# Two gathered weight products, M = (W0+I)(W1+I) - I, with counted waits in registers and M made between the halves

## The chip, the cores and the metric

The kernel runs on one core of a Trainium2 chip. The metric is the device time of one execution in microseconds; the kernel before takes 327.0 us, the median of 3 runs (326.79 to 327.22).

The names used below: PE is TensorE, which multiplies; DVE is VectorE, which adds; POOL is GpSimd, which here copies one matrix out of a table by an index; SP and ACT (SyncE and ScalarE) only issue DMAs here.

## The reference

For each of 64 batch entries there is an input of 128 channels by 2048 columns, in float32. Two channel mixes are applied in turn, each with a residual; the matrices are picked by two integer lists.

```python
W0 = L0_cond_weights[itok_B_0_30]   # one 128x128 matrix per batch entry, of 32
W1 = L1_cond_weights[itok_B_0_15]   # one 128x128 matrix per batch entry, of 16
x = x + einsum('bct,bcd->bdt', x, W0)
x = x + einsum('bct,bcd->bdt', x, W1)
```

In matrix form the output is (I + W1ᵀ)(I + W0ᵀ)x. Input and output are 67.1 MB each; the tables are 3.1 MB.

## The kernel before

**The algebra.** Both mixes become one: with M = W0(W1 + I) + W1, the output is x + Mᵀx. So each entry costs one small product (128x128 by 128x128), one addition that finishes M, one large product over 2048 columns, and one addition of x.

**Tiles.** The batch is cut into 16 groups of 4 entries. A group is one load (`L88`, 4096 KB) and one store (`L193`, 4096 KB); only the last group is stored entry by entry (`L197`, 4 stores of 1024 KB). The buffer `xs` holds 20 entries, which is 5 groups, and the result is written over the input in place. SP issues the loads: the two tables first (`L79`, `L81`), then five groups at once, and from the sixth on each load waits until the store that frees its slots has landed (`L87`). ACT issues the stores.

**One entry.** POOL waits for `m_done` (`L99`), reads the two indices into registers (`L100`, `L101`) and copies three matrices (`L105` to `L107`): W0 transposed into `aT`, W1 + I into `bi`, W1 into `bw`. PE multiplies `aT` and `bi` into `ps_ab` (`L123`); DVE adds `bw` to that, which gives `m` (`L166`). PE then does the product with x in two halves of 1024 columns (`L135`), each half being two matmuls of 512 columns; DVE adds each half to `xs` in place (`L173`). The small product and `m` of the next entry come ahead of the large product and the additions of this one, on PE and on DVE. `aT`, `bi`, `bw` and `m` are double buffers.

**Order.** The order on each engine is the order in which the program is written; the first group is written out, and the other 60 entries are a loop of 3 turns of 20. Waits compare a semaphore with a count: in the loop the count is worked out from the loop's register for each wait.

Of the kernel before, what the change touches and what calls it, by code (L numbers as in the profile page):

```python
# [4 lines left out]

def cond_resid_kernel(nc, x, idx, w, out):


# [27 lines left out]
    with ctx:  # L36
# [7 lines left out]
        w1_sb = sb("w1_sb", [C, S1, C])  # L44
        w1i_sb = sb("w1i_sb", [C, S1, C])
        w0T_sb = sb("w0T_sb", [C, S0, C])
        idx_sb = sb("idx_sb", [1, 2 * (BATCH + 1)], idx.dtype)
        ident = sb("ident", [C, C])
        aT = sb("aT", [C, 2, C])
        bi = sb("bi", [C, 2, C])  # L50
        bw = sb("bw", [C, 2, C])
        m = sb("m", [C, 2, C])
# [11 lines left out]
        ident_done = sem("ident_done")  # L64
        w1i_done = sem("w1i_done")
        picked = sem("picked")
        ab_done = sem("ab_done")
        m_done = sem("m_done")
        half_done = sem("half_done")
        half_added = sem("half_added")  # L70

# [18 lines left out]
        @block.gpsimd  # L90
        def _(pool):
            nc.gpsimd.memset(ident[:, :], 0.0).then_inc(ident_zero, 1)  # L92
            pool.wait_ge(ident_zero, 1)
            nc.gpsimd.affine_select(out=ident[:, :], in_=ident[:, :], compare_op=ALU.not_equal, fill=1.0, base=0,  # L94
                                    pattern=[[-1, C]], channel_multiplier=1).then_inc(ident_done, 1)

            def pick(b, k):

                pool.wait_ge(m_done, b + 1)  # L99
                i = pool.value_load(idx_sb[0:1, bass.ds(b, 1)], min_val=0, max_val=S0 - 1)  # L100
                j = pool.value_load(idx_sb[0:1, bass.ds(b + (BATCH + 1), 1)], min_val=0, max_val=S1 - 1)  # L101
                at = w0T_sb[:, bass.ds(i, 1), :].rearrange("c a d -> c (a d)")
                b1i = w1i_sb[:, bass.ds(j, 1), :].rearrange("c a d -> c (a d)")
                b1 = w1_sb[:, bass.ds(j, 1), :].rearrange("c a d -> c (a d)")
                nc.gpsimd.tensor_copy(aT[:, k, :], at).then_inc(picked, 1)  # L105
                nc.gpsimd.tensor_copy(bi[:, k, :], b1i).then_inc(picked, 1)  # L106
                nc.gpsimd.tensor_copy(bw[:, k, :], b1).then_inc(picked, 1)  # L107

            pool.wait_ge(idx_in, 16)
            pool.wait_ge(w1_in, 16)  # L110
            pool.wait_ge(w1i_done, 1)
            pool.wait_ge(w0_in, 16)
            with pool.Fori(0, BATCH // 2) as u:  # L113
                for k in range(2):
                    pick(u * 2 + k, k)
            pick(BATCH, 0)

        @block.tensor
        def _(pe):
            def product_ab(b, k):  # L120

                pe.wait_ge(picked, b * 3 + 3)
                nc.tensor.matmul(ps_ab[:, k % 2, 0:C], aT[:, k % 2, :], bi[:, k % 2, :],  # L123
                                 start=True, stop=True).then_inc(ab_done, 1)

            def product_x(b, s, loads):
                pe.wait_ge(m_done, b + 3)
                if s % GROUP == 0:
                    pe.wait_ge(x_in[s // GROUP], loads * 16)
                for h in range(2):  # L130

                    pe.wait_ge(half_added, b * 2 + (h + 1))
                    for n in range(2):
                        col = h * HALF + n * BANK
                        last = nc.tensor.matmul(ps_x[:, h, n * BANK:(n + 1) * BANK], m[:, s % 2, :],  # L135
                                                xs[:, s, col:col + BANK], start=True, stop=True)
                    last.then_inc(half_done, 1)

            pe.sem_inc(half_done, 2)
            product_ab(0, 0)  # L140
            for s in range(GROUP):
                product_ab(s + 1, s + 1)
                product_x(s, s, 1)
            with pe.Fori(0, TURNS) as t:
                for n in range(SLOTS):
                    s = (GROUP + n) % SLOTS
                    b = t * SLOTS + (GROUP + n)
                    product_ab(b + 1, s + 1)

                    product_x(b, s, t + (2 if s < GROUP else 1))  # L150

        @block.vector
        def _(dve):
            dve.sem_inc(half_added, 2)
            dve.sem_inc(m_done, 2)
            dve.wait_ge(ident_done, 1)
            dve.wait_ge(w1_in, 16)
            nc.vector.tensor_tensor(w1i_sb[:, :, :], w1_sb[:, :, :],  # L158
                                    ident[:, :].unsqueeze(1).to_broadcast([C, S1, C]),
                                    ALU.add).then_inc(w1i_done, 1)  # L160

            def make_m(b, k):


                dve.wait_ge(ab_done, b + 1)
                nc.vector.tensor_tensor(m[:, k % 2, :], ps_ab[:, k % 2, 0:C], bw[:, k % 2, :],  # L166
                                        ALU.add).then_inc(m_done, 1)

            def add_x(b, s):
                for h in range(2):  # L170
                    dve.wait_ge(half_done, b * 2 + (h + 3))
                    xh = xs[:, s, h * HALF:(h + 1) * HALF]
                    nc.vector.tensor_tensor(xh, ps_x[:, h, :], xh, ALU.add).then_inc(half_added, 1)  # L173

            make_m(0, 0)
            for s in range(GROUP):
                make_m(s + 1, s + 1)
                add_x(s, s)
            with dve.Fori(0, TURNS) as t:
                for n in range(SLOTS):  # L180
                    s = (GROUP + n) % SLOTS
                    b = t * SLOTS + (GROUP + n)
                    make_m(b + 1, s + 1)
                    add_x(b, s)

        @block.scalar
        def _(act):
            act.dma_start(idx_sb[:, :], idx.rearrange("r n -> (r n)").rearrange("(a n) -> a n", a=1)).then_inc(idx_in, 16)

            for g in range(NGROUPS - 1):  # L190
                s = g % GROUPS
                act.wait_ge(half_added, (g + 1) * 2 * GROUP + 2)
                act.dma_start(out[g, :, :], slots_of(s)).then_inc(x_out[s], 16)  # L193
            for n in range(GROUP):
                b = BATCH - GROUP + n
                act.wait_ge(half_added, 2 * b + 4)
                act.dma_start(out[NGROUPS - 1, :, n * T:(n + 1) * T],  # L197
                              xs[:, b % SLOTS, :]).then_inc(x_out_last, 16)
            for s in range(GROUPS):
                act.wait_ge(x_out[s], 16 * len(range(s, NGROUPS - 1, GROUPS)))  # L200
            act.wait_ge(x_out_last, 16 * GROUP)
# [23 lines left out]
```

## Time and profile before

| What | Value |
|---|---|
| Device time, 3 runs | 326.79, 327.00, 327.22 us |
| Profiled execution, its own time | 327.22 us |
| Span in that profile, first to last instruction | 325.2 us |
| Lies around the span | 327.22 - 325.2 = 2.0 us |
| Mean granted TensorE clock | 0.929 of full speed |
| PE / DVE / POOL busy | 255.1 / 172.0 / 50.4 us |
| Read from and written to HBM | 70.26 + 67.11 MB |

The page sums what every engine did over the span. A share of busy time does not say what bounds the kernel. One reads for that what every engine waited for, and in which stretch of the span. In the stretches (`from:to`, length, then busy time and count of PE, PE weight loads, DVE and POOL) the last three columns are the granted TensorE clock, the mean busy share of the 16 DMA engines, and the rate in GB/s. A short stretch can show a share above 1, since packets are counted where they start. In the timeline a row gives the start, the length, engine and line, and in brackets how long the engine had been idle before it and on whom it waited.

### The profile page before, as it was taken

What the parts mean: (1) busy time and instruction counts of PE and PEld (TensorE: products, weight loads), DVE (VectorE), ACT (ScalarE), POOL (GpSimd) and SP (SyncE); (2) the same over time, 40 slices, a digit from 0 to 9 for tenths busy, and PEclk for the clock granted to TensorE, in tenths of its full rate; (3) what the DMA queues carried; (4) which work ended last, traced back from release to release, by engine and by line L of the source; (5) the groups of instructions that cost most, each with busy time, mean ns of one, the idle gap of its engine ahead of it and who ended that gap; (6) DMA issues with size and microseconds to landing.
All of it is one profiled execution on the core that took longest, in us unless ns stands there. A gap on an engine that the chain in (4) does not pass through costs nothing.

```text
span 325.2 us, 3049 instructions
## 1 busy us (share of the span) xinstructions
PE 255.1 (78%) x642; PEld 119.2 (37%) x642; DVE 172.0 (53%) x194; POOL 50.4 (16%) x202
## 2 busy tenths in 40 slices
PE   0149999999999779795997949879694997949900
PEld 0124444444444334342443424334242443414400
DVE  2006777767677616575375735727475275734610
POOL 0110111212221101202011110101111011110000
PEclk9999999999999959998699998979999599977975
DMA  7999999999999999999999999999999999999994
GB/s 306 464 399 443 451 387 443 401 440 443 427 423 437 447 415 427 451 435 411 443 443 423 427 443 439 411 439 451 415 427 447 435 411 443 447 419 423 447 402 207
DMA packets 5333, 137.41 MB, mean 423 GB/s; under 512 B 593, under 2 KB 594, under 8 KB 594
## 3 DMA queue, kind: packets, MB, share of 16 engines
q1 hardware_dynamic: 2592, 70.26, 50.5%
q10 hardware_dynamic: 2738, 67.11, 47.9%
q8 instruction: 2, 0.03, 0.0%
q14 instruction: 1, 0.01, 0.0%
HBM read 70.26 MB, written 67.11 MB: 422 GB/s over the span
## 4 chain that ended last, share of the span: by engine, by line
DMA 52%; PE 38%; issue 2%; DVE 1%; POOLq 1%; POOL 0%; SPq 0%
PE ps_x L135 36%; DMA out<-xs 30%; DMA xs<-x 20%; DMA w0T_sb<-w 3%; PE ps_ab L123 2%; DVE xs L173 1%; POOLq L100 0%; POOLq L101 0%; POOL bw L107 0%; SPq L79 0%; DVE m L166 0%; POOL aT L105 0%; POOLq L113 0%; POOL bi L106 0%; POOLq L106 0%
## 5 line engine op out<-in xcount | busy, mean ns | idle before, releaser
L135 PE MATMUL ps_x<-xs,m 128*128 128x512 f32 x512 | 248.1, 630 | 39.1 <-DMA xs<-x 34.6
L173 DVE TENSOR_TENSOR xs<-ps_x,xs 128x1024 f32<-128x1024 f32 x128 | 156.7, 1224 | 124.4 <-PE ps_x L135 124.4
L135 PEld LDWEIGHTS ps_x<-xs,m 128*128 128x128 f32 x512 | 98.4, 203 | 143.2 <-issue 126.6
L105 POOL COPY aT<-w0T_sb 128x128 f32 x65 | 19.1, 293 | 250.6 <-issue 250.6
L123 PEld LDWEIGHTS ps_ab<-bi,aT 128*128 128x128 f32 x130 | 24.9, 194 | 45.3 <-issue 30.7
L123 PE MATMUL ps_ab<-bi,aT 128*128 128x128 f32 x130 | 25.8, 281 | 14.3 <-POOL bw L107 14.3
L166 DVE TENSOR_TENSOR m<-ps_ab,bw 128x128 f32<-128x128 f32 x65 | 18.3, 281 | 7.5 <-PE ps_ab L123 7.5
L107 POOL COPY bw<-w_sb 128x128 f32 x65 | 19.1, 293 | 0.0
L106 POOL COPY bi<-w1i_sb 128x128 f32 x65 | 19.1, 293 | 0.0
L158 DVE TENSOR_TENSOR w1i_sb<-w_sb,ident 128x2048 f32<-128x2048 f32 x1 | 2.3, 2292 | 5.8 <-DMA w_sb<-w 5.8
L94 POOL TENSOR_SCALAR_AFFINE_SELECT ident<-ident 128x128 f32<-128x128 f32 x1 | 0.3, 292 | 0.2 <-POOL ident L92 0.2
L92 POOL MEMSET ident<- 128x128 f32 x1 | 0.2, 204 | 0.3 <-POOLq L218 0.3
L218 POOL MEMSET const-float32-0.0<- 128x1 f32 x1 | 0.1, 98 | 0.1
L218 POOL MEMSET const-bfloat16-1.0<- 128x1 bf16 x1 | 0.1, 101 | 0.0
L218 POOL MEMSET const-uint8-127<- 128x1 uint8 x1 | 0.1, 101 | 0.0
L218 POOL MEMSET const-float32-1.0<- 128x1 f32 x1 | 0.1, 98 | 0.0
L218 POOL BASE_LOAD x1 | 0.0, 17 | 0.1
## 6 DMA issues: line engine op xcount, KB each, us to landing
xs<-x SPq DMA_DIRECT2D x16, 4096.0 KB, 32.0
out<-xs ACTq DMA_DIRECT2D x15, 4096.0 KB, 46.2
out<-xs ACTq DMA_DIRECT2D x4, 1024.0 KB, 15.4
w0T_sb<-w SPq DMA_DIRECT2D x1, 2048.0 KB, 9.4
w_sb<-w SPq DMA_DIRECT2D x1, 1024.0 KB, 5.0
idx_sb<-idx ACTq DMA_DIRECT2D x1, 0.5 KB
```

The costliest lines, as they stand in the source:

```text
L92: nc.gpsimd.memset(ident[:, :], 0.0).then_inc(ident_zero, 1)
L94: nc.gpsimd.affine_select(out=ident[:, :], in_=ident[:, :], compare_op=ALU.not_equal, fill=1.0, base=0, pattern=[[-1, C]], channel_multipl ...
L105: nc.gpsimd.tensor_copy(aT[:, k, :], at).then_inc(picked, 1)
L106: nc.gpsimd.tensor_copy(bi[:, k, :], b1i).then_inc(picked, 1)
L107: nc.gpsimd.tensor_copy(bw[:, k, :], b1).then_inc(picked, 1)
L123: nc.tensor.matmul(ps_ab[:, k % 2, 0:C], aT[:, k % 2, :], bi[:, k % 2, :], start=True, stop=True).then_inc(ab_done, 1)
L135: last = nc.tensor.matmul(ps_x[:, h, n * BANK:(n + 1) * BANK], m[:, s % 2, :], xs[:, s, col:col + BANK], start=True, stop=True)
L158: nc.vector.tensor_tensor(w1i_sb[:, :, :], w1_sb[:, :, :], ident[:, :].unsqueeze(1).to_broadcast([C, S1, C]), ALU.add).then_inc(w1i_done, 1)
L166: nc.vector.tensor_tensor(m[:, k % 2, :], ps_ab[:, k % 2, 0:C], bw[:, k % 2, :], ALU.add).then_inc(m_done, 1)
L173: nc.vector.tensor_tensor(xh, ps_x[:, h, :], xh, ALU.add).then_inc(half_added, 1)
L218: nc = bacc.Bacc("TRN2", target_bir_lowering=False, num_devices=1)
```

## The change

**M by another formula.** M = (W0 + I)(W1 + I) - I is the same matrix. DVE adds the identity to both tables in place, once, at the start: to W1 (2048 columns, as before, but no longer into a second table) and to the W0 table (4096 columns, new). POOL then copies two matrices an entry instead of three, and DVE subtracts the identity where it added `bw`.

**Indices.** The two lists are stored side by side, with a row of zeros ahead of and behind them, so one register load fetches both.

**Order on DVE.** The M of the next entry is made between the two halves' additions of this entry; before it stood ahead of both. It has no wait of its own: half 0 of this entry's large product stands behind the small product on PE, so that half's wait covers it.

**Waits.** Each engine keeps one count in a register, raised by one an entry, and compares all its waits with it. `half_done` is split in `half0_done` and `half1_done`; `half_added` becomes `half1_added`. PE waits for `m_done` ahead of half 0 and for `half1_added` ahead of half 1.

The rows below are the instructions of one engine as they stand in the program, with the semaphores each waits for in brackets; `w_sb` there, and in the trace, is `w1_sb`. DVE, from the first M on, in the kernel before:

```order
L166 TENSOR_TENSOR m<-ps_ab,bw 128x128 [waits ab_done] x2
L173 TENSOR_TENSOR xs<-ps_x,xs 128x1024 [waits half_done] x2
L166 TENSOR_TENSOR m<-ps_ab,bw 128x128 [waits ab_done]
L173 TENSOR_TENSOR xs<-ps_x,xs 128x1024 [waits half_done] x2
L166 TENSOR_TENSOR m<-ps_ab,bw 128x128 [waits ab_done]
```

and in the changed kernel, from the start:

```order
L169 TENSOR_TENSOR w_sb<-ident,w_sb 128x2048 [waits w1_in,ident_done]
L169 TENSOR_TENSOR w0T_sb<-ident,w0T_sb 128x4096 [waits w0_in]
L174 TENSOR_TENSOR m<-ps_ab,ident 128x128 [waits ab_first]
L180 TENSOR_TENSOR xs<-ps_x,xs 128x1024 [waits half0_done]
L174 TENSOR_TENSOR m<-ps_ab,ident 128x128
L180 TENSOR_TENSOR xs<-ps_x,xs 128x1024 [waits half1_done]
L187 REGISTER_ALU
L180 TENSOR_TENSOR xs<-ps_x,xs 128x1024 [waits half0_done]
```

`m` has moved from ahead of the two additions to between them, and its wait is gone (the one left, `ab_first`, is for the very first M); an addition over 4096 columns stands new ahead of everything.

PE, the second entry, in the kernel before (`m` and `xs` in, `ps_x` out is the large product; `picked` counts POOL's copies):

```order
L123 MATMUL ps_ab<-bi,aT 128x128 [waits picked]
L135 MATMUL ps_x<-xs,m 128x512 [waits half_added,m_done]
L135 MATMUL ps_x<-xs,m 128x512
L135 MATMUL ps_x<-xs,m 128x512 [waits half_added]
L135 MATMUL ps_x<-xs,m 128x512
```

and in the changed kernel:

```order
L125 MATMUL ps_ab<-bi,aT 128x128 [waits picked]
L137 MATMUL ps_x<-xs,m 128x512 [waits m_done]
L137 MATMUL ps_x<-xs,m 128x512
L137 MATMUL ps_x<-xs,m 128x512 [waits half1_added]
L137 MATMUL ps_x<-xs,m 128x512
L146 REGISTER_ALU
```

The matmuls are in the same order; the first of them waits for `m_done` alone, and one register instruction an entry closes it.

POOL, one entry of the loop, in the kernel before:

```order
L100 ISA [waits m_done]
L100 TENSOR_LOAD idx_sb
L100 ISA x2
L101 ISA
L101 TENSOR_LOAD idx_sb
L101 ISA x2
L105 ISA
L105 COPY aT<-w0T_sb 128x128
L106 ISA
L106 COPY bi<-w1i_sb 128x128
L107 REGISTER_ALU
L107 COPY bw<-w_sb 128x128
```

and in the changed kernel:

```order
L103 ISA [waits m_done]
L103 TENSOR_LOAD idx_sb
L107 ISA
L107 COPY aT<-w0T_sb 128x128
L108 ISA
L108 COPY bi<-w_sb 128x128
```

One index load, its checks and one copy are gone. The diff, cut to its core:

```diff
-        w1i_sb = sb("w1i_sb", [C, S1, C])
         w0T_sb = sb("w0T_sb", [C, S0, C])
-        idx_sb = sb("idx_sb", [1, 2 * (BATCH + 1)], idx.dtype)
+        idx_sb = sb("idx_sb", [1, BATCH + 2, 2], idx.dtype)
         ident = sb("ident", [C, C])
         aT = sb("aT", [C, 2, C])
         bi = sb("bi", [C, 2, C])
-        bw = sb("bw", [C, 2, C])
...
-            def pick(b, k):
-                pool.wait_ge(m_done, b + 1)
-                i = pool.value_load(idx_sb[0:1, bass.ds(b, 1)], min_val=0, max_val=S0 - 1)
-                j = pool.value_load(idx_sb[0:1, bass.ds(b + (BATCH + 1), 1)], min_val=0, max_val=S1 - 1)
-                at = w0T_sb[:, bass.ds(i, 1), :].rearrange("c a d -> c (a d)")
-                b1i = w1i_sb[:, bass.ds(j, 1), :].rearrange("c a d -> c (a d)")
-                b1 = w1_sb[:, bass.ds(j, 1), :].rearrange("c a d -> c (a d)")
-                nc.gpsimd.tensor_copy(aT[:, k, :], at).then_inc(picked, 1)
-                nc.gpsimd.tensor_copy(bi[:, k, :], b1i).then_inc(picked, 1)
-                nc.gpsimd.tensor_copy(bw[:, k, :], b1).then_inc(picked, 1)
+            def pick(row, k, name):
+                subject_reg = pool.alloc_register(f"subject_{name}")
+                condition_reg = pool.alloc_register(f"condition_{name}")
+                pool.wait_ge(m_done, row)
+                pool.reg_load([subject_reg, condition_reg],
+                              idx_sb[0:1, bass.ds(row, 1), :].rearrange("p b r -> p (b r)"))
+                subject = pool.snap(subject_reg, donate=True, min_val=0, max_val=S0 - 1)
+                condition = pool.snap(condition_reg, donate=True, min_val=0, max_val=S1 - 1)
+                nc.gpsimd.tensor_copy(aT[:, k, :], w0T_sb[:, bass.ds(subject, 1), :].rearrange("c a d -> c (a d)"))
+                nc.gpsimd.tensor_copy(bi[:, k, :], w1_sb[:, bass.ds(condition, 1), :]
+                                      .rearrange("c a d -> c (a d)")).then_inc(picked, 1)
             pool.wait_ge(idx_in, 16)
-            pool.wait_ge(w1_in, 16)
-            pool.wait_ge(w1i_done, 1)
-            pool.wait_ge(w0_in, 16)
-            with pool.Fori(0, BATCH // 2) as u:
+            pool.wait_ge(w1_ident, 1)
+            pool.wait_ge(w0_ident, 1)
+            with pool.Fori(1, BATCH + 1, 2) as row:
                 for k in range(2):
-                    pick(u * 2 + k, k)
-            pick(BATCH, 0)
+                    pick(row + k, k, f"turn{k}")
+            pick(BATCH + 1, 0, "behind")
...
-            def product_ab(b, k):
-                pe.wait_ge(picked, b * 3 + 3)
-                nc.tensor.matmul(ps_ab[:, k % 2, 0:C], aT[:, k % 2, :], bi[:, k % 2, :],
-                                 start=True, stop=True).then_inc(ab_done, 1)
-            def product_x(b, s, loads):
-                pe.wait_ge(m_done, b + 3)
-                if s % GROUP == 0:
-                    pe.wait_ge(x_in[s // GROUP], loads * 16)
+            def product_ab(k):
+                pe.wait_ge(picked, count)
+                nc.tensor.matmul(ps_ab[:, k % 2, 0:C], aT[:, k % 2, :], bi[:, k % 2, :], start=True, stop=True)
+            def product_x(s):
                 for h in range(2):
-                    pe.wait_ge(half_added, b * 2 + (h + 1))
+                    if h == 0:
+                        pe.wait_ge(m_done, count)
+                    else:
+                        pe.wait_ge(half1_added, count)
                     for n in range(2):
                         col = h * HALF + n * BANK
                         last = nc.tensor.matmul(ps_x[:, h, n * BANK:(n + 1) * BANK], m[:, s % 2, :],
                                                 xs[:, s, col:col + BANK], start=True, stop=True)
-                    last.then_inc(half_done, 1)
-            pe.sem_inc(half_done, 2)
-            product_ab(0, 0)
+                    last.then_inc(half0_done if h == 0 else half1_done, 1)
...
+            def batch(s):
+                product_ab(s + 1)
+                if s % GROUP == 0:
+                    pe.wait_ge(x_in[s // GROUP], loaded)
+                product_x(s)
+                pe.reg_add(count, count, 1)
+            count = pe.alloc_register("count")
+            loaded = pe.alloc_register("loaded")
+            pe.reg_mov(count, 3)
+            pe.reg_mov(loaded, 16)
+            pe.sem_inc(picked, 1)
+            pe.wait_ge(picked, 2)
+            nc.tensor.matmul(ps_ab[:, 0, 0:C], aT[:, 0, :], bi[:, 0, :], start=True, stop=True).then_inc(ab_first, 1)
             for s in range(GROUP):
-                product_ab(s + 1, s + 1)
-                product_x(s, s, 1)
-            with pe.Fori(0, TURNS) as t:
+                batch(s)
...
+            def add_ident(w_sb, n):
+                return nc.vector.tensor_tensor(w_sb[:, :, :], ident[:, :].unsqueeze(1).to_broadcast([C, n, C]),
+                                               w_sb[:, :, :], ALU.add)
+            def make_m(k):
+                nc.vector.tensor_tensor(m[:, k % 2, :], ps_ab[:, k % 2, 0:C], ident[:, :],
+                                        ALU.subtract).then_inc(m_done, 1)
+            def add_half(s, h):
+                dve.wait_ge(half0_done if h == 0 else half1_done, count)
+                xh = xs[:, s, h * HALF:(h + 1) * HALF]
+                return nc.vector.tensor_tensor(xh, ps_x[:, h, :], xh, ALU.add)
+            def batch(s):
+                add_half(s, 0)
+                make_m(s + 1)
+                add_half(s, 1).then_inc(half1_added, 1)
+                dve.reg_add(count, count, 1)
...
+            count = dve.alloc_register("count")
+            dve.reg_mov(count, 1)
             dve.sem_inc(m_done, 2)
+            dve.sem_inc(half1_added, 3)
             dve.wait_ge(ident_done, 1)
             dve.wait_ge(w1_in, 16)
-            nc.vector.tensor_tensor(w1i_sb[:, :, :], w1_sb[:, :, :],
-                                    ident[:, :].unsqueeze(1).to_broadcast([C, S1, C]),
-                                    ALU.add).then_inc(w1i_done, 1)
-            def make_m(b, k):
-                dve.wait_ge(ab_done, b + 1)
-                nc.vector.tensor_tensor(m[:, k % 2, :], ps_ab[:, k % 2, 0:C], bw[:, k % 2, :],
-                                        ALU.add).then_inc(m_done, 1)
-            def add_x(b, s):
-                for h in range(2):
-                    dve.wait_ge(half_done, b * 2 + (h + 3))
-                    xh = xs[:, s, h * HALF:(h + 1) * HALF]
-                    nc.vector.tensor_tensor(xh, ps_x[:, h, :], xh, ALU.add).then_inc(half_added, 1)
-            make_m(0, 0)
+            add_ident(w1_sb, S1).then_inc(w1_ident, 1)
+            dve.wait_ge(w0_in, 16)
+            add_ident(w0T_sb, S0).then_inc(w0_ident, 1)
+            dve.wait_ge(ab_first, 1)
+            make_m(0)
             for s in range(GROUP):
-                make_m(s + 1, s + 1)
-                add_x(s, s)
-            with dve.Fori(0, TURNS) as t:
+                batch(s)
+            with dve.Fori(0, TURNS):
                 for n in range(SLOTS):
-                    s = (GROUP + n) % SLOTS
-                    b = t * SLOTS + (GROUP + n)
-                    make_m(b + 1, s + 1)
-                    add_x(b, s)
+                    batch((GROUP + n) % SLOTS)
         @block.scalar
         def _(act):
-            act.dma_start(idx_sb[:, :], idx.rearrange("r n -> (r n)").rearrange("(a n) -> a n", a=1)).then_inc(idx_in, 16)
+            act.dma_start(idx_sb[:, :, :].rearrange("a n r -> a (n r)"),
+                          idx.rearrange("n r -> (n r)").rearrange("(a n) -> a n", a=1)).then_inc(idx_in, 16)
             for g in range(NGROUPS - 1):
                 s = g % GROUPS
-                act.wait_ge(half_added, (g + 1) * 2 * GROUP + 2)
+                act.wait_ge(half1_added, (g + 1) * GROUP + 3)
                 act.dma_start(out[g, :, :], slots_of(s)).then_inc(x_out[s], 16)
             for n in range(GROUP):
                 b = BATCH - GROUP + n
-                act.wait_ge(half_added, 2 * b + 4)
+                act.wait_ge(half1_added, b + 4)
                 act.dma_start(out[NGROUPS - 1, :, n * T:(n + 1) * T],
                               xs[:, b % SLOTS, :]).then_inc(x_out_last, 16)
             for s in range(GROUPS):
     arrays = {
         "x": np.ascontiguousarray(np.asarray(x).reshape(B // group, group, C, T).transpose(0, 2, 1, 3)
                                   .reshape(B // group, C, group * T)),
-        "idx": np.pad(np.stack([np.asarray(itok_B_0_30), np.asarray(itok_B_0_15)]), ((0, 0), (0, 1))),
+        "idx": np.pad(np.stack([np.asarray(itok_B_0_30), np.asarray(itok_B_0_15)], axis=1), ((1, 1), (0, 0))),
```

## Rows read from the trace of the kernel before

**Rows 1.** Page, parts 1 and 2: busy time by engine; the span in forty slices.
```profile
PE 255.1 (78%) x642; PEld 119.2 (37%) x642; DVE 172.0 (53%) x194; POOL 50.4 (16%) x202
...
DMA  7999999999999999999999999999999999999994
```

**Rows 2.** Page, part 3: DMA queues with packets, MB, share of 16 engines.
```profile
q1 hardware_dynamic: 2592, 70.26, 50.5%
q10 hardware_dynamic: 2738, 67.11, 47.9%
q8 instruction: 2, 0.03, 0.0%
...
HBM read 70.26 MB, written 67.11 MB: 422 GB/s over the span
```

**Rows 3.** Stretches of the span: engines' busy time, granted clock, DMA share, GB/s.
```profile
0.00:1.70 1.70, 0.00 (x0) 0.00 (x0) 0.00 (x0) 0.72 (x7) 1.00 0.00 0
1.70:10.00 8.30, 0.00 (x0) 0.00 (x0) 2.29 (x1) 0.00 (x0) 1.00 1.04 411
...
39.40:64.60 25.20, 25.20 (x71) 12.04 (x70) 18.13 (x21) 5.36 (x21) 1.00 0.99 414
64.60:291.60 227.00, 192.49 (x489) 89.95 (x487) 130.18 (x149) 38.26 (x150) 0.93 1.00 433
291.60:320.50 28.90, 16.84 (x38) 7.46 (x38) 10.39 (x11) 0.77 (x3) 0.80 0.98 421
...
323.00:324.00 1.00, 0.00 (x0) 0.00 (x0) 0.00 (x0) 0.00 (x0) 0.50 0.08 33
324.00:325.20 1.20, 0.00 (x0) 0.00 (x0) 0.00 (x0) 0.00 (x0) 0.50 0.00 0
```

**Rows 4.** Waits of SyncE's DMA queue: line and releaser; total us, times, longest.
```profile
SPq L88 <- DMA out<-xs: 251.8, 11, 60.2
```

**Rows 5.** Timeline of the last four batches: start us, us, what [idle before].
```profile
291.69 5.87 PE L135 MATMUL ps_x<-xs,m 128*128 128x512 f32 x8 [4.65 <-DMA xs<-x]
...
298.85 11.31 ACTq L197 DMA_DIRECT2D out<-xs  x4
...
308.56 1.23 DVE L173 TENSOR_TENSOR xs<-ps_x,xs 128x1024 f32<-128x1024 f32 x1 [0.49 <-PE ps_x L135]
```

**Rows 6.** Page, part 6: DMA issues, count, KB each, median us to landing.
```profile
out<-xs ACTq DMA_DIRECT2D x4, 1024.0 KB, 15.4
```

**Rows 7.** Timeline of one batch early in the program.
```profile
27.15 3.60 PE L135 MATMUL ps_x<-xs,m 128*128 128x512 f32 x8
28.27 0.28 DVE L166 TENSOR_TENSOR m<-ps_ab,bw 128x128 f32<-128x128 f32 x1
...
29.07 1.23 DVE L173 TENSOR_TENSOR xs<-ps_x,xs 128x1024 f32<-128x1024 f32 x1 [0.52 <-PE ps_x L135]
...
29.98 0.29 POOL L105 COPY aT<-w0T_sb 128x128 f32 x1 [11.33 <-issue]
...
30.70 0.30 PEld L135 LDWEIGHTS ps_x<-xs,m 128*128 128x128 f32 x2
```

**Rows 8.** Timeline of the start.
```profile
5.84 2.29 DVE L158 TENSOR_TENSOR w1i_sb<-w_sb,ident 128x2048 f32<-128x2048 f32 x1 [5.84 <-DMA w_sb<-w]
12.58 0.29 POOL L105 COPY aT<-w0T_sb 128x128 f32 x1 [11.07 <-issue]
...
13.40 0.79 PE L123 MATMUL ps_ab<-bi,aT 128*128 128x128 f32 x2 [13.40 <-POOL bw L107]
...
14.28 0.29 POOL L105 COPY aT<-w0T_sb 128x128 f32 x1 [0.94 <-issue]
...
20.45 6.64 PE L135 MATMUL ps_x<-xs,m 128*128 128x512 f32 x8 [4.55 <-issue]
```

**Rows 9.** Chain that ended last, first transfer: start us, us, what.
```profile
1.21 9.43 DMA w0T_sb<-w
```

**Rows 10.** DMA queues within 57.5 to 59.5 us: packets, MB, share.
```profile
q8 instruction: 1, 0.02, 2.9%
```

More of the change, by code:

```diff
@@ L64, in cond_resid_kernel @@
         ident_done = sem("ident_done")
-        w1i_done = sem("w1i_done")
+        w1_ident = sem("w1_ident")
+        w0_ident = sem("w0_ident")
         picked = sem("picked")
-        ab_done = sem("ab_done")
+        ab_first = sem("ab_first")
         m_done = sem("m_done")
-        half_done = sem("half_done")
-        half_added = sem("half_added")
+        half0_done = sem("half0_done")
+        half1_done = sem("half1_done")
+        half1_added = sem("half1_added")
         def slots_of(s):
@@ L145, in _ @@
+            with pe.Fori(0, TURNS):
                 for n in range(SLOTS):
                     s = (GROUP + n) % SLOTS
-                    b = t * SLOTS + (GROUP + n)
-                    product_ab(b + 1, s + 1)
-                    product_x(b, s, t + (2 if s < GROUP else 1))
+                    if s == 0:
+                        pe.reg_add(loaded, loaded, 16)
+                    batch(s)
         @block.vector
         def _(dve):
-            dve.sem_inc(half_added, 2)
+            def add_ident(w_sb, n):
+                return nc.vector.tensor_tensor(w_sb[:, :, :], ident[:, :].unsqueeze(1).to_broadcast([C, n, C]),
+                                               w_sb[:, :, :], ALU.add)
@@ L176, in _ @@
+            make_m(0)
             for s in range(GROUP):
-                make_m(s + 1, s + 1)
-                add_x(s, s)
-            with dve.Fori(0, TURNS) as t:
+                batch(s)
+            with dve.Fori(0, TURNS):
                 for n in range(SLOTS):
-                    s = (GROUP + n) % SLOTS
-                    b = t * SLOTS + (GROUP + n)
-                    make_m(b + 1, s + 1)
-                    add_x(b, s)
+                    batch((GROUP + n) % SLOTS)
         @block.scalar
```

## The prediction

> **What bounds the kernel now.** The page comes first. PE is busy for 78% of the span, DVE for 53%, POOL for 16%, while the sixteen DMA engines stand at 9 in every slice but the first and the last [rows 1]. The two data queues fill 50.5% and 47.9% of the sixteen engines' time, and 137.4 MB go over HBM in 325.2 us [rows 2]. So the question is whether DMA ever has nothing to do, and the stretches answer it: nothing moves until 1.7 us; from there to 320.5 us the share is 0.98 or more in every stretch shown, and through the long middle, where loads and stores run side by side, it is 1.00 at 433 GB/s [rows 3]. At the end only a few engines are left: in the microsecond from 323 a share of 0.08, which is 0.08 x 16 = 1.3 engines, and nothing after 324.
>
> SyncE's queue waits 251.8 us in all for stores to land before it may issue the next load [rows 4]. PE waits for data too: in the last group it had been idle 4.65 us for its load [rows 5]. That is a ring of buffers behind a saturated transfer, not a slow engine. The profiled execution is then 1.7 us (start) + 318.8 us (transfer at full share) + 3.5 us (the last engines) + 1.2 us (last landing and end) = 325.2 us, and 2.0 us around the span make 327.2; the median of the three runs is 327.0, and I forecast from that.
>
> How much room does the computing have? A load and a store of one group are 2 x 4.19 MB, at 433 GB/s 19.4 us. PE needs for a group, the slow first entry after its wait included, from 291.69 to 308.56 = 16.9 us [rows 5]. So 2.5 us a group are spare, 0.6 us an entry, before the computing could pace anything. At the end, the four last stores are 4.19 MB or 9.7 us of transfer, and full transfer ends at 320.5; the fourth one's megabyte is due at about 320.5 - 2.4 = 318.1. Its addition is done at 308.56 + 1.23 = 309.8 and its issue at 298.85 + 11.31 = 310.2 [rows 5], and these four take a median of 15.4 us to land [rows 6], six times the 2.4 us that one needs alone. So 8 us of queued work lie ahead of the last store.
>
> **The change, part by part.**
>
> *Bytes.* The tables and x are as before; the index list grows from 130 to 132 integers. Cost 0, bounds 0 and 0.
>
> *M between the halves.* Today M is made at 28.27 to 28.55, and PE loads it as weights at 30.70: 2.15 us early [rows 7]. Now it follows the first addition: 29.07 + 1.23 = 30.30, and M takes 0.28, so it is ready at 30.58, 0.12 us ahead of PE's need. The comfortable lead is turned into a near tie, and what is late next is this M. Behind the waiting PE stand half 0, half 1, the next small product, and DVE waits for them. The second addition, which began at 30.79 behind PE, still does, since DVE is free at 30.58. Bounds: at best nothing, since PE's order of matmuls is the same; at worst the whole addition and M (1.51 us an entry) lie open. Below nothing is excluded while DMA is the bound. I take 0 to 0.1 us an entry, by the row 0.12 away; that makes a group 17.3 us, still under 19.4. The worst end makes it 16.9 + 4 x 1.51 = 22.9 us, over by 3.5.
>
> *POOL: one index load and one copy fewer, but later.* A pick's first copy starts at 29.98, 1.43 us after the M it waits for [rows 7]. M at 30.58 moves it to 32.0 at the latest; two copies of 0.29 bring it to 32.6, and PE's next small product comes one entry after 30.7, at about 34.3. Nothing on the path; without the second index load it is earlier still. Cost 0; the bounds are 0 and, if the pick took twice its 1.43 us, still 0.
>
> *Waits against one register.* The trace shows no such wait by itself. Register instructions are fewer on every engine. Bounds: a gain or loss of some tenths an entry, either side of nothing; the spare 0.6 us an entry hides it. I take 0.
>
> *The identity added to the W0 table.* The one to W1 takes 2.29 us for 2048 columns [rows 8], so 4096 take 4.6 us. W0 has landed at 1.21 + 9.43 = 10.6 us [rows 9]; DVE is done at 15.2. POOL's first copy came 1.9 us after the landing, the first small product 0.8 us after the copy, taking 0.79 us, and the second pick 1.7 us after the first [rows 8]. Even with these unchanged the second small product is over by 15.2 + 1.9 + 1.7 + 0.8 + 0.8 = 20.4 us, and PE begins with x at 20.45, when its load is in. So it is hidden, just; with one index load fewer in each pick, by a microsecond or more. If the cover failed, the first store would slip; the five loads issued at once and the tables are 24.1 MB, which keep DMA busy until 1.7 + 24.1/0.433 = 57 us, and the first group is done by 39.4. That is a second cover, of 18 us.
>
> *The addition's traffic.* It reads and writes 2 MB of SBUF while loads come in. During the W1 one the share was 1.04 over the stretch [rows 3, 8], so no loss is to be seen. Bounds 0 and the whole 4.6 us if DMA stood still meanwhile; I take 0.
>
> Sum: 0 on DMA's side, and every term on the computing side is covered. Forecast 327.0 us.
>
> **The rivals.**
>
> *A: instruction fetches fall away (faster).* Two packets of instructions, 0.03 MB, come over the same DMA engines in the span [rows 2]. One of them takes 2.9% of sixteen engines in 2 us, which is 0.93 us of one engine [rows 10]. Since the very last engine sets the end, both on that one engine would be worth 1.9 us: 325.1; one of them, 326.1. For it: the changed program has fewer instructions an entry. Against: two packets over sixteen engines meet the last one seldom, and its lateness of 3.5 us is larger than both. On this the Trainium skill, page "Runtime: NRT & Kernel Launch", section "Instruction fetch mechanics", says that an engine fetches its program in blocks of 16 KiB by its own DMA queue, and that a taken branch out of the fetched window forces a fetch before the engine goes on. By that rule a shorter loop body would gain; the trace agrees on the size of a packet, but shows two of them in the whole span and not some in each of three loop turns, so I leave this rival small.
>
> *B: PE waits for M in every entry (slower).* Place: the wait for `m_done` ahead of half 0. It decides once an entry loses over 2.5 / 4 = 0.63 us, as then a group takes longer than its 19.4 us of transfer, and each further microsecond is paid in about 15 groups. At the worst end, 3.5 x 15 = 52 us: 379. At 0.7 us an entry, 0.3 x 15 = 4.5 us: 331.5. For it: the lead shrinks from 2.15 to 0.12 us. Against: five times that lead would have to be missing.
>
> *C: the last DMA engine's lateness moves.* It is 3.5 us now [rows 3] and no row says what makes it. The stretch from 39.4 to 64.6, where stores set in, runs at 414 instead of 433 GB/s, so how loads and stores interleave has some effect. Other issue times could shift it by perhaps 0.3 to 1 us to either side: 326.2 or 327.8.
>
> *D: the change doesn't do what it says.* The order on DVE shows M between the additions, so this is left only for its saving: all of it is in the shade. That is the forecast itself.
>
> **How the numbers follow.** What a measurement of this kernel can tell from no change is about 0.2%, 0.65 us. Forecast (covered everywhere) 0.78; A 0.06; B 0.03; C 0.13, of which 0.07 faster and 0.06 slower. That is faster 0.13, same 0.78, slower 0.09. The likeliest case alone spans 326.5 to 327.5. The range reaches into C on both sides and into A's single packet: 326.2 to 327.8. B's far end and A's double packet are left out, with less than 0.1 together.
>
> **What would show it.** In the changed profile DMA should stand at 9 in the same 38 slices, with 433 GB/s in the middle, the last load landing at 291.6, and the last engines alone from 320.5 on. M should end 0.1 us ahead of PE's weight load, or PE be later by a tenth; PE's waits for loads should stay near 3 us a group. DVE should show one addition of 4.6 us, and PE begin with x at 20.45 all the same. POOL's busy time should fall from 50.4 by a third, and DVE's rise by 4.6. The prediction is wrong if a slice in the middle falls under 9, if PE's idle time goes over from the loads to DVE in every entry, or if the end moves by more than the last engines' tail.

## The result: 325.6 us, and the time came out of the last DMA engine

The changed kernel takes 325.62 us, the median of 6 runs (325.52 to 326.00), where the kernel before takes 327.11 us in the same comparison (326.79 to 327.28). The ratio is 0.9959, with a 95% interval of 0.9946 to 0.9971. So it is faster by 0.4%, 1.5 us. The forecast was 327.0, with a range from 326.2: the direction forecast (no change) and the range are both wrong, the latter by 0.6 us. Now and then an execution of any kernel here takes 2 to 6 us longer than its others, which the medians hardly show but some intervals do, and where the recorded one was such, no lateness is given for it.

In both profiles the computing has changed as the forecast said it would, and it is hidden as it said. These are lines of the page of the changed kernel: first the span and its instructions of every kind, then busy times, the DMA share in forty slices, and the queues.

```profile
span 324.3 us, 2230 instructions
...
PE 253.3 (78%) x642; PEld 118.5 (37%) x642; DVE 176.4 (54%) x195; POOL 35.1 (11%) x137
...
DMA  8999999999999999999999999999999999999996
...
q1 hardware_dynamic: 2592, 70.26, 50.7%
q10 hardware_dynamic: 2738, 67.11, 48.1%
q8 instruction: 2, 0.03, 0.0%
q14 instruction: 1, 0.01, 0.0%
```

Against [rows 1] POOL is busy 35.1 us instead of 50.4, and DVE 176.4 instead of 172.0. Neither is where the time went: DMA stands at 9 in all 38 slices between the ends, as before, and the packets and bytes of the two data queues are the same as in [rows 2]. But the page of the kernel before gave its span as "325.2 us, 3049 instructions", and this one has 2230. I had that line before me and made nothing of it.

The stretches of the changed kernel, to be held against [rows 3] (the last three columns are clock, DMA share and GB/s):

```profile
64.60:291.60 227.00, 192.62 (x485) 89.77 (x484) 128.37 (x146) 25.41 (x96) 0.94 1.00 432
291.60:320.50 28.90, 14.96 (x41) 6.77 (x39) 11.81 (x13) 1.59 (x6) 0.83 0.99 424
320.50:321.00 0.50, 0.00 (x0) 0.00 (x0) 0.00 (x0) 0.00 (x0) 0.50 0.63 262
...
322.00:323.00 1.00, 0.00 (x0) 0.00 (x0) 0.00 (x0) 0.00 (x0) 0.50 0.14 57
323.00:324.00 1.00, 0.00 (x0) 0.00 (x0) 0.00 (x0) 0.00 (x0) 0.50 0.04 16
```

The middle runs at 432 GB/s (433 before), and full transfer ends at about 320.5 us in both. The difference is behind that: in the microsecond from 323 the share was 0.08 and is now 0.04. The trace marks when each DMA engine finishes its sixteenth of the last store. Before, the last came 3.84 us after the first; now it comes 2.76 us after it. These 1.1 us are the whole change of the profiled executions (327.22 to 326.00 us) but 0.1. Before, one engine is late by itself; in the changed kernel two are, and they end 0.11 us apart.

M behaves as worked out. The timeline of one entry (start us, us, what), which answers [rows 7]:

```profile
26.02 3.60 PE L137 MATMUL ps_x<-xs,m 128*128 128x512 f32 x8
...
27.93 1.23 DVE L180 TENSOR_TENSOR xs<-ps_x,xs 128x1024 f32<-128x1024 f32 x1 [0.71 <-PE ps_x L137]
...
29.08 0.28 DVE L174 TENSOR_TENSOR m<-ps_ab,ident 128x128 f32<-128x128 f32 x1
...
29.56 0.30 PEld L137 LDWEIGHTS ps_x<-xs,m 128*128 128x128 f32 x2
29.65 1.23 DVE L180 TENSOR_TENSOR xs<-ps_x,xs 128x1024 f32<-128x1024 f32 x1 [0.29 <-PE ps_x L137]
```

M is done at 29.36 and loaded at 29.56: a lead of 0.20 us where 0.12 was expected and 2.15 stood before, and PE's list of waits has none for `m`. PE's period stays 29.67 - 26.02 = 3.65 us. At the start the longer addition is hidden too, as [rows 8] let one work out:

```profile
10.69 4.43 DVE L169 TENSOR_TENSOR w0T_sb<-ident,w0T_sb 128x4096 f32<-128x4096 f32 x1 [2.49 <-DMA w0T_sb<-w]
16.36 0.29 POOL L107 COPY aT<-w0T_sb 128x128 f32 x1 [14.85 <-issue]
...
17.91 0.80 PE L125 MATMUL ps_ab<-bi,aT 128*128 128x128 f32 x2 [0.18 <-POOL bi L108]
...
20.43 5.53 PE L137 MATMUL ps_x<-xs,m 128*128 128x512 f32 x8 [1.72 <-DMA xs<-x]
```

In this trace PE's first entry takes 5.53 us and not 6.64, and the first store is issued at 38.22 us instead of 39.36. The first experiments start from that. Later traces show that it does not belong to the change: in `b_order`, where PE was idle for 4.54 us ahead of x as in the kernel before, the entry took 5.64 us, and in `a_late`, after 1.73 us, it took 6.75.

### The profile page after: what moved, and what is told of

Same layout as the page of the kernel before. It is cut to its first block, busy times and chain, and to the rows that moved or that the text cites. A ratio compares the mean times of both kernels' runs of the same rounds, so it can differ in the third digit from the quotient of the medians.

```text
span 324.3 us, 2230 instructions
## 1 busy us (share of the span) xinstructions
PE 253.3 (78%) x642; PEld 118.5 (37%) x642; DVE 176.4 (54%) x195; POOL 35.1 (11%) x137
## 4 chain that ended last, share of the span: by engine, by line
DMA 74%; PE 19%; DVE 2%; SPq 0%; issue 0%
DMA xs<-x 38%; DMA out<-xs 36%; PE ps_x L137 18%; DVE xs L180 2%; PE ps_ab L125 1%; SPq L82 0%; SPq L80 0%
## 5 line engine op out<-in xcount | busy, mean ns | idle before, releaser
L174 DVE TENSOR_TENSOR m<-ps_ab,ident 128x128 f32<-128x128 f32 x65 | 18.3, 281 | 2.6 <-PE ps_ab L155 2.6
L108 POOL COPY bi<-w_sb 128x128 f32 x65 | 19.1, 293 | 0.0
L169 DVE TENSOR_TENSOR w0T_sb<-ident,w0T_sb 128x4096 f32<-128x4096 f32 x1 | 4.4, 4426 | 2.5 <-DMA w0T_sb<-w 2.5
L169 DVE TENSOR_TENSOR w_sb<-ident,w_sb 128x2048 f32<-128x2048 f32 x1 | 2.3, 2292 | 5.9 <-DMA w_sb<-w 5.9
```

Of the source, the lines that this page charges most:

```text
L108: nc.gpsimd.tensor_copy(bi[:, k, :], w1_sb[:, bass.ds(condition, 1), :] .rearrange("c a d -> c (a d)")).then_inc(picked, 1)
L169: return nc.vector.tensor_tensor(w_sb[:, :, :], ident[:, :].unsqueeze(1).to_broadcast([C, n, C]), w_sb[:, :, :], ALU.add)
```

## The experiments

The theories at the outset: **S**, the earlier first store of the changed kernel changes how loads and stores interleave and so how evenly the engines end; **P**, POOL's index loads and copies burden one DMA engine; **L**, the layout of memory; and chance. **N**, the number of executed sequencer instructions, came up when the first four had been measured.

### Control, an earlier store, a later store, a shifted layout

The control is the kernel before, unchanged (`same`).

> The kernel before, unchanged, as a control: ratio 1.000 and about 327.1 us. Its trace tells whether the lateness of the last DMA engine belongs to the kernel. If it does, the last four stores again end with one engine 3 to 4 us behind the first; if it is chance of a run, that number is another one here (2 to 4.5 us) and the gain of the changed kernel could not be tied to any of its parts.

Measured: 327.10 us, ratio 1.0014 (0.9981 to 1.0047), and in its trace the last engine ends 3.73 us behind the first (3.84 in the other profile). So the lateness is not the chance of one run. All five kernels here with some 3,050 instructions give 3.26 to 3.84 us, so differences under 0.6 us mean little.

`b_warm` gives the kernel before work on PE ahead of the first x:

```diff
                 product_ab(s + 1, s + 1)
+                if s == 0:
+                    pe.wait_ge(ident_done, 1)
+                    pe.wait_ge(w1_in, 16)
+                    for _ in range(4):
+                        nc.tensor.matmul(ps_d[:, 0:C], ident[:, :], w1_sb[:, 0, :], start=True, stop=True)
                 product_x(s, s, 1)
```

> The kernel before with four more small products on PE, whose result nobody reads, between the second small product and the first product with x. They should raise the granted clock before x comes, so the first entry takes 5.5 us or less instead of 6.6 and the first store is issued at 38.3 or earlier instead of 39.4, as in the changed kernel. Theory S (the moment of the first stores against the loads sets how evenly the engines end): 325.6 us, ratio 0.996. Rivals P (fewer index loads and copies on POOL relieve the slow engine) and L (another layout of memory): 327.1, ratio 1.000, since neither is touched here.

Measured: 327.06 us, ratio 1.0007 (0.9997 to 1.0018), last engine 3.76 us behind. Nothing gained, but the run did not do what it was built for: PE's first entry still took 6.38 us, and the first store was issued at 39.27 us, where 38.3 was wanted (39.36 before). It says nothing on theory S.

`a_late` holds the first store of the changed kernel back:

```diff
                 act.wait_ge(half1_added, (g + 1) * GROUP + 3)
+                if g == 0:
+                    act.wait_ge(half1_done, GROUP + 1)
                 act.dma_start(out[g, :, :], slots_of(s)).then_inc(x_out[s], 16)
```

> The changed kernel, but ACT also waits for the second half of the fifth entry before it issues the first store: issued at about 40.6 instead of 38.2 us, 1.2 us later than in the kernel before. Theory S: the gain goes or changes, 326.6 to 327.5 us, ratio 0.999 to 1.001. Rivals P and L: 325.6 us, ratio 0.996, as the first store's moment means nothing to them.

Measured: 325.85 us, ratio 0.9967 (0.9954 to 0.9979), last engine 2.57 us behind. The first store was issued at 42.09 us, later than in either kernel, and the gain stays. That speaks against theory S; the other side of it comes with `b_order` below.

`b_idx132` pads the index list of the kernel before:

```diff
-        idx_sb = sb("idx_sb", [1, 2 * (BATCH + 1)], idx.dtype)
+        idx_sb = sb("idx_sb", [1, 2 * (BATCH + 2)], idx.dtype)
...
-        "idx": np.pad(np.stack([...]), ((0, 0), (0, 1))),
+        "idx": np.pad(np.stack([...]), ((0, 0), (0, 2))),
```

> The kernel before with the index list padded to 132 integers, as long as in the changed kernel, so that what lies behind it in both memories moves by 8 bytes. Rival L in the form that this shift matters: 325.6 us, ratio 0.996. Theories S and P: 327.1 us, ratio 1.000.

Measured: 326.96 us, ratio 0.9999 (0.9990 to 1.0008). This shift is not the cause. Other differences in layout, as the missing second W1 table, came along in `b_formula` and were not tested alone; `a_regs` and `a_incact` below move the time without touching any table.

### One part of the change at a time

The packet records of these traces show where the last engine loses its time. A store of a group is 128 packets, 8 on each DMA engine. Nearly all take 1213 ns, but in each store about 8 take some 15 to 60 ns longer, as many as one engine's share. Summed from 60 us on, the small excess (under 100 ns a packet) is 3.2 us in the kernel before and in `same`, 2.4 in the changed one and 1.9 in `a_late`; of the kernels below, 1.4 in `a_unrolled` and 4.1 in `a_incact`. The landings show the same: the last engine's part of the fifth store comes 1.9 us after the first engine's in the kernel before, and that of the fifteenth 3.9 us after it; in `a_incact` the two are 2.2 and 5.5 us. So an engine seems to be slowed a little, all the time, and more in the kernel before. The records of packets do not name their engine; that it is mostly one is read from their number.

`b_formula` is the kernel before with the new `pick`, the identity added to both tables and M = ps_ab - I; its core:

```diff
+            add_ident(w1_sb, S1).then_inc(w1_ident, 1)
+            add_ident(w0T_sb, S0).then_inc(w0_ident, 1)
...
-                nc.vector.tensor_tensor(m[:, k % 2, :], ps_ab[:, k % 2, 0:C], bw[:, k % 2, :],
-                                        ALU.add).then_inc(m_done, 1)
+                nc.vector.tensor_tensor(m[:, k % 2, :], ps_ab[:, k % 2, 0:C], ident[:, :],
+                                        ALU.subtract).then_inc(m_done, 1)
```

> The kernel before with the new formula and the new picks alone (two copies, one index load an entry, the identity added to both tables, one count of picked an entry); the order on VectorE, the waits of PE and VectorE and their counts stay as they were. Theory P (the traffic of POOL's index loads and copies slows one DMA engine): nearly all of the gain, 325.6 to 326.0 us, ratio 0.996, and the last engine 2.6 to 2.9 us behind the first instead of 3.8. Theory N (the number of sequencer instructions does it, wherever they stand): POOL's share of the instructions removed, so about half, 326.2 to 326.6. If it is the waits or the order on PE and VectorE: 327.1.

Measured: 326.21 us, ratio 0.9969 (0.9958 to 0.9981), with 2473 instructions. That is 0.9 us of the gain, three fifths. The time is what N said, but the interval (325.8 to 326.5 us) reaches what P said too.

`b_order` is the kernel before with M made between the halves:

```diff
                     nc.vector.tensor_tensor(xh, ps_x[:, h, :], xh, ALU.add).then_inc(half_added, 1)
+                    if h == 0:
+                        make_m(b + 1, s + 1)
...
-                make_m(s + 1, s + 1)
                 add_x(s, s)
```

> The kernel before with one part: M of the next entry made between the two halves. Theories P and N: 327.1 us, ratio 1.000, the last engine 3.7 us behind. If the rhythm of VectorE against the transfers is the cause: 325.6, ratio 0.996. If PE came to wait for M, PE's period of 3.66 us an entry would grow; the forecast said 0 to 0.1 us, and no time lost.

Measured: 327.31 us, ratio 1.0019 (0.9982 to 1.0056). The order is worth nothing that can be measured, to either side. Its first store was issued at 38.36 us, as early as in the changed kernel (38.22), and no time was gained: with `a_late`, theory S falls from both sides.

`a_loads` adds index loads to the changed kernel:

```diff
+                for n in range(3):
+                    ra = pool.alloc_register(f"ra_{name}_{n}")
+                    rb = pool.alloc_register(f"rb_{name}_{n}")
+                    pool.reg_load([ra, rb], idx_sb[0:1, bass.ds(row, 1), :].rearrange("p b r -> p (b r)"))
+                    va = pool.snap(ra, donate=True, min_val=0, max_val=S0 - 1)
+                    nc.gpsimd.tensor_copy(tiny[:, n, bass.ds(row, 1)], w0T_sb[:, bass.ds(va, 1), 0:1] ...)
```

> The changed kernel with three more index loads an entry, each followed by a copy of one column into a tile that nobody reads (260 index loads in all; the kernel before has 130, the changed one 65). Theory P in the form that index loads do it: slower than before, 327.1 us or more, the last engine 4 us or more behind the first. Theory N: some 450 instructions more, 326.2 to 326.6. Otherwise 325.6.

Measured: 388.26 us, the median of six executions that scatter widely: one took 338.19 us, the others 383.10 to 391.79; the trace is of one of 389.84. It doesn't tell P from N, because a new bound hides both: the chain that ended last, from its page, no longer runs through DMA.

```profile
PE 35%; POOLq 28%; issue 22%; DVE 7%; POOL 4%; DMA 2%; SPq 0%
PE ps_x L144 31%; POOLq L111 13%; POOLq L104 12%; DVE xs L187 5%; PE ps_ab L132 4%; DMA w0T_sb<-w 2%; POOL bi L115 2%; POOLq L113 2%; DVE w0T_sb L176 1%; POOL tiny L113 1%; POOL aT L114 1%; DVE m L181 1%; POOLq L114 0%; POOLq L122 0%; SPq L
```

PE waits for the picks (L104 and L111 are the index loads), which is the shape of rival B with another cause. All readings below are of kernels in which DMA is the bound.

`a_regs` puts instructions back that do nothing:

```diff
                 pool.wait_ge(m_done, row)
...
+                for _ in range(6):
+                    pool.sem_inc(spare_pool, 1)
...
                 dve.reg_add(count, count, 1)
+                for _ in range(6):
+                    dve.sem_inc(spare_dve, 1)
```

> The changed kernel with six more semaphore increments an entry on VectorE and six on POOL, on semaphores that nobody waits for: about 780 sequencer instructions more, which brings the count back to that of the kernel before, without any of its loads, copies or waits. Theory N: the gain is gone, 327.1 us, ratio 1.000, the last engine 3.7 us behind. Theory P: 325.6 us, ratio 0.996, the last engine 2.6 to 2.8 us behind.

Measured: 326.72 us, ratio 0.9992 (0.9982 to 1.0001), last engine 3.58 us behind. The trace counts 2878 instructions, 648 more than in the changed kernel and not 780, as some were built into other instructions; the semaphore updates are 771 more, where the change had taken away 257. No load, no copy and no wait has come back, and three quarters of the gain are gone. So most of the gain needs no P. How much is left for it this run does not say exactly, as it has more increments than the change took away.

### The number of instructions, on an engine that does nothing else

`a_incact`:

```diff
                 act.dma_start(out[g, :, :], slots_of(s)).then_inc(x_out[s], 16)
+                with act.Fori(0, 20):
+                    for _ in range(4):
+                        act.sem_inc(spare_act, 1)
```

> The changed kernel; after each of the first 15 stores is issued, ScalarE, which has nothing else to do, runs a loop of 20 turns with 4 semaphore increments each, on a semaphore that nobody waits for: with the loop's own two instructions 6 x 20 x 15 = 1,800 sequencer instructions more. Nothing that computes or moves data is touched. Theory N (each executed instruction costs time on the DMA side, wherever it runs; by the runs so far (327.1 - 325.6) / 819 = 1.8 ns each): 325.6 + 3.3 = 328.9 us, ratio 1.005, the last engine 6 us behind the first. Rival: only instructions on the engines that compute count (through their rhythm): 325.6 us, ratio 0.996.

Measured: 328.83 us, ratio 1.0049 (1.0007 to 1.0091); 328.9 was expected. The page and the stretches at its end:

```profile
span 326.8 us, 4045 instructions
...
DMA  8999999999999999999999999999999999999993
...
q8 instruction: 2, 0.03, 0.0%
q14 instruction: 2, 0.02, 0.0%
```

```profile
64.60:291.60 227.00, 191.65 (x487) 89.58 (x485) 129.52 (x147) 25.63 (x96) 0.94 1.00 433
...
320.50:321.00 0.50, 0.00 (x0) 0.00 (x0) 0.00 (x0) 0.00 (x0) 0.50 0.40 164
...
323.00:324.00 1.00, 0.00 (x0) 0.00 (x0) 0.00 (x0) 0.00 (x0) 0.50 0.08 33
324.00:325.00 1.00, 0.00 (x0) 0.00 (x0) 0.00 (x0) 0.00 (x0) 0.50 0.06 25
325.00:326.00 1.00, 0.00 (x0) 0.00 (x0) 0.00 (x0) 0.00 (x0) 0.50 0.04 16
```

The middle is as in the changed kernel: 433 GB/s (432) and a share of 1.00. After 320.5 us a share of 0.08 to 0.04, which is about one engine of sixteen, goes on until 326, 2 us longer than in the changed kernel. Its last engine ends 5.41 us behind the first. The loops on ScalarE do not hold the stores up: the first is issued at 38.46 us and the fifteenth at 291.8 (38.22 and 293.0 in the changed kernel).

`a_waitact` has waits that are long over in the place of the increments:

```diff
+                with act.Fori(0, 20):
+                    for n in range(8):
+                        act.wait_ge((idx_in, w1_in, w0_in)[n % 3], 16)
```

> As the last, but with 8 waits on semaphores long reached instead of 4 increments, which are built as 4 instructions of two waits each: the same 1,800 instructions, of which none writes a semaphore. Theory N: 328.9 us too. If it is the writing of semaphores that costs: clearly less than with increments, 325.6 to 327.

Measured: 327.98 us, ratio 1.0001 (0.9963 to 1.0039), again with 4045 instructions. The interval is wide and does not part it from the kernel before. The step from the changed kernel is plainer: the fastest of 12 executions of that kernel in the same comparison (`after2`) took 325.42 us, the fastest of 14 here 327.82, the fastest of 12 of `a_incact` 328.49. So it lies between the two expectations, and the greater part of the cost comes with instructions that write nothing: by the medians (327.98 - 325.62) / 1,815 = 1.3 ns each. The 1,200 increments cost a further 0.85 us, 0.7 ns each.

`a_unrolled` writes all loops out; its core on PE, with the same on DVE and POOL:

```diff
-                pe.wait_ge(picked, count)
+                pe.wait_ge(picked, b + 3)
...
-            for s in range(GROUP):
-                batch(s)
-            with pe.Fori(0, TURNS):
+            for b in range(BATCH):
+                batch(b)
```

> The changed kernel without its loops: all 64 entries written out on TensorE, VectorE and GpSimd, each wait against a constant, the index rows at fixed places. Some 350 executed instructions fewer (of 2,230), but 946 instead of 369 instructions of program to fetch. Theory N: 0.6 us faster than the changed kernel, 325.0 us, ratio 0.994. Theory F (fetching the program is what costs): slower than the changed kernel by 0.9 us for each further packet of instructions that meets the last engine, 326 to 327.5.

Measured: 325.33 us, ratio 0.9913 (0.9870 to 0.9955; the interval is wide, the medians of this comparison are 325.33 and 327.12). From its page:

```profile
span 323.4 us, 1900 instructions
...
DMA packets 5340, 137.49 MB, mean 425 GB/s; under 512 B 593, under 2 KB 594, under 8 KB 594
...
q8 instruction: 5, 0.08, 0.1%
q14 instruction: 5, 0.04, 0.0%
```

It fetches more program, five packets of 16 KB instead of two and five of 8 KB instead of one, and is the fastest of all, with its last engine 2.04 us behind. Theory F falls. It beats both kernels: 0.3 us under the changed one and 1.8 us under the one before, by 330 executed instructions fewer. The Trainium skill, page "Runtime: NRT & Kernel Launch", section "Instruction fetch mechanics", has an engine refill its instructions in blocks of 16 KiB by a queue of its own. The five packets of q8 agree with it; those of q14 are half as long.

`after2` is the changed kernel again.

> The changed kernel again, as a control beside the other three: 325.6 us, ratio 0.996, the last engine 2.8 us behind the first.

Measured: 325.90 us, ratio 0.9943 (0.9897 to 0.9989); within 0.3 us of its first time. Its recorded execution took 331.54 us, so the lateness expected was not read.

### All kernels side by side

The time is the median; the last column is the time from the first DMA engine's end to the last one's in the last store of the recorded execution.

| Kernel | Instructions in the trace | Time, us | Last engine behind the first, us |
|---|---|---|---|
| `a_unrolled` | 1900 | 325.33 | 2.04 |
| changed | 2230 | 325.62 | 2.76 |
| `a_late` | 2231 | 325.85 | 2.57 |
| `b_formula` | 2473 | 326.21 | |
| `a_regs` | 2878 | 326.72 | 3.58 |
| `b_order` | 3049 | 327.31 | 3.26 |
| `b_idx132` | 3049 | 326.96 | 3.49 |
| before | 3049 | 327.11 | 3.84 |
| `same` | 3049 | 327.10 | 3.73 |
| `b_warm` | 3066 | 327.06 | 3.76 |
| `a_waitact` | 4045 | 327.98 | |
| `a_incact` | 4045 | 328.83 | 5.41 |

In all ten kernels with a lateness, the recorded execution's own time less that lateness is nearly the same, 323.1 to 323.5 us (before: 327.22 - 3.84 = 323.4; `a_incact`: 328.52 - 5.41 = 323.1). So what tells these kernels apart is how late the last engine ends, and hardly anything else.

With 1.3 ns an instruction and 0.7 ns an increment, the change from before (819 instructions and 257 semaphore updates fewer by the trace) comes to 1.06 + 0.18 = 1.2 us of the 1.5 measured. `b_formula`, with 243 and 125 more than the changed kernel, should be at 326.0 (measured 326.2), `a_unrolled` at 325.2 (325.3), and `a_regs`, with 648 and 771 more, at 327.0 (326.7). So these two prices hold to some 0.3 us, and the 0.3 us of the gain that they leave is not accounted for; P may have a part in it.

## Why the prediction was wrong, point by point

- **What bounds the kernel**: right. DMA without a gap, at 432 to 433 GB/s in the middle of both kernels.
- **M between the halves, POOL's picks, the start, the addition's traffic**: right. PE's waits for loads came to 3.1 us a group (3 expected). The lead of M came out at 0.20 us (0.12), DVE's addition at 4.43 us (4.6), x began at 20.43 us (20.45), POOL fell by 30% (a third). `b_order` at 327.31 us shows that the order alone gains nothing.
- **"Waits against one register." ... "I take 0."** is the step that failed, and with it the sentence under the sum, that there is 0 on DMA's side and every term on the computing side is covered. I saw that register instructions became fewer on every engine, and priced them only by the time they take on their own engine, where they are indeed covered. But executed instructions have a second price, on the last DMA engine, which nothing covers: 1.3 ns each by `a_waitact`. At that price the 819 that fell away, those of the waits and those of POOL's picks together, make seven tenths of the gain. The parts on POOL and on the waits both left this price out. No row showed it, but the bound should have been wider: the last engine is alone on the path to the end, so anything that touches it counts in full.
- **Rival A (instruction fetches)** gave 325.1 to 326.1, and the time fell into it, by luck: both kernels fetch the same three packets, and `a_unrolled` fetches ten and is faster. The prediction counted two; the third, of 8 KB, is on q14.
- **Rival B** did not happen in the changed kernel. `a_loads` shows what it costs when POOL falls out of its cover: 61 us by the median, 11 us in the fastest execution.
- **Rival C (the last engine's lateness moves)** was the right place. Its size was set too small (0.3 to 1 us; the tail shortened by 1.1 and the time by 1.5), and its cause was named wrongly as the interleaving of loads and stores, which `b_order` and `a_late` speak against. As its chance to the faster side was 0.07, this is where most of the missing chance belonged.

What stays open: why executed instructions slow one DMA engine. Every time here comes from executions whose instructions were recorded, so the runs can't tell whether it is the instruction itself or the record of it that goes over that engine. In the second case this part of the gain would belong to the measurement and would be absent where nothing is recorded. Which engine it is was not settled either.

## What to carry to other kernels

Where DMA is busy without a gap, read the stretches behind the last full one: how long a single engine works alone there is a part of the time, and a change can move it without touching a byte. Count the executed instructions of all engines, those that only set registers or wait included; the page gives the number beside the span, and 800 fewer were worth about a microsecond here, in executions that were recorded. And price a removed instruction twice, once on its own engine and once on whatever is the bound.

## What the runs showed of the hardware that was not expected

- An executed sequencer instruction cost 1.3 ns at the end of this kernel, which is bound by DMA, on ScalarE with nothing else to do, and a semaphore increment 0.7 ns more. On VectorE and GpSimd the 648 instructions and 771 increments of `a_regs` cost 1.1 us together.
- The sixteen engines do not end together: with equal bytes they lie 2.0 to 5.4 us apart, and about 8 store packets of the 128 in a store take 15 to 60 ns over the usual 1213 ns.
- An index load on POOL takes very different times. These are the rows of the source view for POOL's index loads (duration in ns, least/median/most, then the start of the first and the last), of the kernel before (one register a load), of the changed kernel and of `a_loads` (two registers a load):

```profile
L100 POOLq TENSOR_LOAD <-idx_sb x65: 287/548/1197, 11.0 to 299.1; - x65
```

```profile
L103 POOLq TENSOR_LOAD <-idx_sb x65: 510/975/1803, 15.5 to 300.5; - x65
```

```profile
L111 POOLq TENSOR_LOAD <-idx_sb x195: 502/518/3275, 16.1 to 376.7; - x195
```

  One load of two registers takes 0.5 us at the least, 1.0 in the middle in the changed kernel, and up to 3.3 us in the other. With four of them an entry POOL fell behind: its copies into `aT` start at 104.18 and again at 108.98 us, 4.8 us apart, where PE needs 3.65 us an entry.
